# A Mamba block on one core: its causal convolution and u*D as diagonal products on TensorE, its gating as one VectorE operation per chunk, and its step-size functions dealt out over four states

## Time and profile before

| | |
|---|---|
| time, median of 3 runs | 2332.41 us (2330.38 to 2333.96) |
| time of the profiled execution | 2330.47 us |
| span of the profiled execution | 2328.7 us |
| busy over the span | PE 1908.6, DVE 1461.4, ACT 886.2, POOL 614.1 us |
| first scan of the Mamba block starts | 206.59 us from the span's start |
| gating of units 0, 1, 2 and 3 ends | 328.5, 444.3, 564.5 and 672.1 us |
| unit 1 (328.5 to 444.3): busy | PE 86.91, DVE 99.21, ACT 66.10, POOL 71.97 us, granted clock 0.84 |

### The profile page before, as it was taken

How to read it: one execution, slowest core, us unless ns; L and a number is a source line. 1 busy time by engine, 2 the same in 40 slices (tenths; PEclk the granted TensorE clock), 3 DMA queues, 4 the chain that set the end, 5 groups by cost and what they waited for, 6 DMA issues and landing times. The chain is left out here.

```text
span 2328.7 us, 35892 instructions
## 1 busy us (share of the span) xinstructions
PE 1908.6 (82%) x13980; PEld 1176.8 (51%) x13980; DVE 1461.4 (63%) x2672; ACT 886.2 (38%) x1388; POOL 614.1 (26%) x489
## 2 busy tenths in 40 slices
PE   5957777776565998694899999999999999984596
PEld 4732232323222554453666667666675666753474
DVE  3754888979965211304777877777777777765232
ACT  3015646454413111002454554545545455440010
POOL 0006575746520000001132322323223132231101
PEclk9976787889785999896999999999999999996798
DMA  6010000000006988403010110110111011001684
GB/s 191 1 35 0 0 0 0 0 0 1 0 0 242 375 341 328 148 10 84 2 35 9 42 42 2 42 42 1 42 43 33 11 42 42 2 1 42 206 253 126
DMA packets 49100, 164.01 MB, mean 70 GB/s; under 512 B 11671, under 2 KB 28363, under 8 KB 40043
## 3 DMA queue, kind: packets, MB, share of 16 engines
q1 hardware_dynamic: 48170, 160.22, 21.6%
q0 software_dynamic: 768, 1.57, 0.2%
HBM read 152.54 MB, written 8.45 MB: 69 GB/s over the span
## 5 line engine op out<-in xcount | busy, mean ns | idle before, releaser
L1792 PE MATMUL enc_g<-s_enc_h1T,s_enc_w 96*128 96x512 f32 x576 | 262.2, 605 | 16.0 <-ACT s_enc_h1T L1622 16.0
L854 DVE TENSOR_TENSOR_SCAN s_mam_state<-mam_da,s_mam_dbu 128x512 f32<-128x512 f32 x192 | 220.7, 1205 | 83.9 <-ACT mam_da L662 51.5
L1579 POOL TENSOR_TENSOR s_enc_var<-s_enc_var,s_enc_neg_half 128x2 f32<-128x2 f32 x96 | 67.2, 700 | 743.3 <-DVE s_enc_var L1916 743.3
L546 POOL TENSOR_TENSOR s_mam_dbu<-s_mam_dtu,s_mam_b 128x1536 f32<-128x1536 f32 x64 | 220.0, 3440 | 152.4 <-DVE s_mam_state L854 147.9
L767 PE MATMUL mam_y<-s_mam_hc,s_kept_ident 128*128 128x512 f32 x384 | 210.2, 691 | 0.5 <-DVE s_mam_hc L860 0.5
L1802 PE MATMUL enc_g<-s_enc_w,s_enc_gT 128*128 128x192 f32 x1152 | 199.6, 330 | 0.9 <-ACT s_enc_gT L1660 0.9
L1868 DVE TENSOR_SCALAR s_enc_kbd<-s_enc_kT,s_kept_head_rows 96x512 f32<-96x512 f32 x192 | 187.0, 1041 | 17.1 <-ACT s_enc_kT L1630 17.1
L662 ACT ACTIVATE mam_da<-s_mam_dt,s_mam_decay 128x480 f32<-128x480 f32 x192 | 124.0, 659 | 182.4 <-DVE s_mam_state L854 179.0
L1802 PEld LDWEIGHTS enc_g<-s_enc_w,s_enc_gT 128*128 128x128 f32 x1152 | 185.9, 190 | 6.0 <-issue 1.7
L1728 PE MATMUL enc_g<-s_enc_hT,s_enc_w_qkv 96*96 96x512 f32 x384 | 172.6, 603 | 19.6 <-ACT s_enc_hT L1622 13.5
L1792 PEld LDWEIGHTS enc_g<-s_enc_h1T,s_enc_w 96*128 96x128 f32 x576 | 106.8, 192 | 146.7 <-issue 146.7
(11 more groups left out here) (336 smaller groups left out, 3436.3 us busy)
## 6 DMA issues: line engine op xcount, KB each, us to landing
s_ffn_w<-ffn_w SPq DMA_DIRECT2D x64, 1152.0 KB, 16.9
s_enc_w<-enc_w SPq DMA_DIRECT2D x24, 576.0 KB, 8.9
s_moe_wi<-moe_wi SPq DMA_DIRECT2D x23, 576.0 KB, 5.3
s_moe_wo<-moe_wo SPq DMA_DIRECT2D x23, 576.0 KB, 4.3
s_tok_x<-x_grid SPq DMA_DIRECT2D x6, 1296.0 KB, 12.4
s_enc_rows<-enc_rows SPq DMA_DIRECT2D x12, 576.0 KB, 6.6
s_enc_w_qkv<-enc_w_qkv SPq DMA_DIRECT2D x12, 432.0 KB, 3.5
s_tok_w_raw<-tok_w SPq DMA_DIRECT2D x3, 960.0 KB
```

What stands on the lines that cost most here:

```text
L546: nc.gpsimd.tensor_tensor(dbu[s % 2][:, :, :], dtu[n % 2][:, :, :], b_sb[s % 2][:, :].unsqueeze(1).broadcast_to([P, CI, HTOK]), ALU.mult). ...
L854: nc.vector.tensor_tensor_scan(state[s % 2][:, c, :], da_bank[q % 2][:, :], dbu[s % 2][:, c, :], 0.0, ALU.mult, ALU.add).then_inc(scanned, 1)
L1792: mm = nc.tensor.matmul(ring.bank(use)[:, :], w_1[f // 2 % 2][:, j, m * P:(m + 1) * P], h1T[:, j, :], start=(j == 0), stop=(j == 1))
```

```diff
@@ -416,7 +416,7 @@
         dbu = [sb(f"mam_dbu{i}", [P, CI, HTOK]) for i in range(2)]
         state = [sb(f"mam_state{i}", [P, CI, HTOK]) for i in range(2)]
         hc = [sb(f"mam_hc{i}", [P, CI, HTOK]) for i in range(2)]
-        yv = sb("mam_y_full", [P, CI, HTOK])
+        taps = sb("mam_taps", [P, CI, 5, P])
         sumT = sb("mam_sumT", [HD2, 2, HTOK])
         res = sb("mam_res", [P, HT, D])
         bn = sb("mam_bn", [P, HT, 8])
...
@@ -428,26 +428,29 @@
         c_bank = bank("mam_c_ps")
         y_bank = [bank(f"mam_y{i}") for i in range(3)]
 
-        C_AT, BURST_AT, PROJ_AT, DT_AT, Z_AT = {2: 0, 3: 1, 4: 2}, 6, 7, {8: 0, 9: 1, 10: 2}, {11: 0, 12: 1, 13: 2}
-        CONV_AT, MID_AT, LOW_AT, SUM_AT = {3: 0, 4: 1, 5: 2}, 10, 12, {5: 0, 7: 1}
+        CONV_AT = {1: (("c", 0), ("c", 1)), 2: (("v", 0),), 3: (("c", 2),), 4: (("v", 1),), 5: (("v", 2),)}
+        BURST_AT, PROJ_AT, DT_AT, Z_AT = 6, 7, {8: 0, 9: 1, 10: 2}, {13: 0, 14: 1, 15: 2}
+        MID_AT, LOW_AT, SUM_AT, XT_AT = 10, 12, {5: 0, 7: 1}, 14
+        PARTS_AT = {8: ((0, "abs"), (0, "relu"), (0, "exp"), (0, "one")), 9: ((1, "abs"), (1, "relu"), (0, "ln"), (0, "less")),
+                    10: ((2, "abs"), (2, "relu"), (1, "exp"), (1, "one")), 11: ((1, "ln"), (1, "less"), (2, "exp"), (2, "one")),
+                    12: ((2, "ln"), (2, "less"))}
         POOL_AT = {9: ("rest", ), 10: ("less0", "more0"), 11: ("low", "size0"), 12: ("less1", "drive0"), 13: ("more1", "size1"),
                    14: ("less2", "drive1"), 15: ("more2", "size2", "drive2")}
 
         def uses(n, k):
             m, out = n + 1, []
             if m < N:
-                if k == 0 and m % 2 == 0:
-                    out += [("xT", m, i) for i in range(2)]
-                if k == 1:
+                if k == 0:
                     out += [("xd", m, i) for i in range(2)]
-                if k in C_AT:
-                    out += [("c", m, C_AT[k])]
+                out += [(name, m, c) for name, c in CONV_AT.get(k, ())]
                 if k == PROJ_AT:
                     out += [("proj", m, 0)]
                 if k in DT_AT:
                     out += [("dt", m, DT_AT[k])]
                 if k in Z_AT:
                     out += [("z", m, Z_AT[k])]
+            if k == XT_AT and n % 2 == 0 and n + 2 < N:
+                out += [("xT", n + 2, i) for i in range(2)]
             if n == 2 and k in SUM_AT:
                 out += [("sum", 0, SUM_AT[k])]
             if n == 3 and k in (1, 2):
...
@@ -455,7 +458,9 @@
             return out
 
         plan = [("xT", 0, m) for m in range(2)]
-        plan += [(name, 0, m) for name, count in (("xd", 2), ("c", CI), ("proj", 1), ("dt", CI), ("z", CI)) for m in range(count)]
+        first = [(name, 0, i) for name, i in (("c", 0), ("c", 1), ("v", 0), ("c", 2), ("v", 1), ("v", 2))]
+        plan += [("xd", 0, m) for m in range(2)] + first
+        plan += [(name, 0, m) for name, count in (("proj", 1), ("dt", CI), ("z", CI)) for m in range(count)]
         plan += [("b", 0, 0), ("b", 0, 1)]
         for s in range(N * NS):
             plan += [("b", 0, s + 2)] if s + 2 < N * NS else []
...
@@ -500,6 +505,10 @@
             for i in range(2):
                 nc.gpsimd.memset(plus_minus[:, i:i + 1], 1.0 - 2.0 * i).then_inc(setup, 1)
             pool.wait_ge(setup, 5)
+            pool.wait_ge(w_sem[0], 64)
+            for c in range(CI):
+                for k, at in enumerate((0, 1, 2, 3, 6)):
+                    nc.gpsimd.tensor_tensor(taps[:, c, k, :], kept.ident[:, :], cst[:, c, at:at + 1].broadcast_to([P, P]), ALU.mult).then_inc(taps_ready, 1)
 
             def rest_of(m):
                 pool.wait_ge(top_ready, m + 1)
...
@@ -585,16 +594,12 @@
                 elif name == "xd":
                     ins = nc.scalar.activation(xd[:, i, :], src[0:HD2, :], ACT.Identity, bias=b_bm[:, 2 * (m % 2) + i:2 * (m % 2) + i + 1])
                 elif name == "c":
-                    if i == 0 and m:
-                        act.wait_ge(conv_ready, CI * m)
                     x_t = xpad[:, i, :, 3:PAD] if m % 2 == 0 else xpad[:, i, :, PAD - 1:2:-1]
-                    nc.scalar.copy(x_t, by_image(src[:, :])).then_inc(ring.free(use), 1)
-                    ring.wait_read(act, use)
+                    ins = nc.scalar.copy(x_t, by_image(src[:, :]))
+                elif name == "v":
                     if i == 0 and m:
                         act.wait_ge(dt_ready, CI * m)
-                    nc.scalar.activation(by_image(conv[:, i, :]), xpad[:, i, :, 0:SEQ], ACT.Identity, bias=cst[:, i, 4:5],
-                                         scale=cst[:, i, 0:1]).then_inc(conv_first, 1)
-                    return
+                    ins = nc.scalar.activation(conv[:, i, :], src[:, :], ACT.Identity, bias=cst[:, i, 4:5])
                 elif name == "z":
                     ins = nc.scalar.copy(gate[m % 3][:, i, :], src[:, :])
                 elif name == "proj":
...
@@ -617,19 +622,25 @@
                     return
                 ins.then_inc(ring.free(use), 1)
 
-            def softplus_parts(m, c):
-                use = ("dt", m, c)
-                ring.wait_full(act, use)
-                if m:
-                    act.wait_ge(dt_ready, CI * m)
-                if m >= 2:
-                    act.wait_ge(da_ready, CI * NS * (m - 1))
-                step(nc.scalar.activation(dte[:, c, :], ring.bank(use)[:, :], ACT.Abs, bias=cst[:, c, 5:6]))
-                nc.scalar.activation(dt[m % 2][:, c, :], ring.bank(use)[:, :], ACT.Relu, bias=cst[:, c, 5:6]).then_inc(ring.free(use), 1)
-                step(nc.scalar.activation(dte[:, c, :], dte[:, c, :], ACT.Exp, scale=-1.0))
-                step(nc.scalar.activation(conv[:, c, :], dte[:, c, :], ACT.Identity, bias=plus_minus[:, 0:1]))
-                step(nc.scalar.activation(dt1[:, c, :], conv[:, c, :], ACT.Ln))
-                nc.scalar.activation(conv[:, c, :], conv[:, c, :], ACT.Identity, bias=plus_minus[:, 1:2]).then_inc(parts_ready, 1)
+            def softplus_part(m, c, what):
+                use, x = ("dt", m, c), ring.bank(("dt", m, c))[:, :]
+                if what == "abs":
+                    ring.wait_full(act, use)
+                    if m:
+                        act.wait_ge(dt_ready, CI * m)
+                    step(nc.scalar.activation(dte[:, c, :], x, ACT.Abs, bias=cst[:, c, 5:6]))
+                elif what == "relu":
+                    if m >= 2:
+                        act.wait_ge(da_ready, CI * NS * (m - 1))
+                    nc.scalar.activation(dt[m % 2][:, c, :], x, ACT.Relu, bias=cst[:, c, 5:6]).then_inc(ring.free(use), 1)
+                elif what == "exp":
+                    step(nc.scalar.activation(dte[:, c, :], dte[:, c, :], ACT.Exp, scale=-1.0))
+                elif what == "one":
+                    step(nc.scalar.activation(conv[:, c, :], dte[:, c, :], ACT.Identity, bias=plus_minus[:, 0:1]))
+                elif what == "ln":
+                    step(nc.scalar.activation(dt1[:, c, :], conv[:, c, :], ACT.Ln))
+                else:
+                    nc.scalar.activation(conv[:, c, :], conv[:, c, :], ACT.Identity, bias=plus_minus[:, 1:2]).then_inc(parts_ready, 1)
 
             def mid_of(m):
                 act.wait_ge(rest_ready, m + 1)
...
@@ -643,7 +654,7 @@
 
             def silu_u(m):
                 for c in range(CI):
-                    act.wait_ge(conv_ready, CI * m + c + 1)
+                    ring.wait_read(act, ("v", m, c))
                     nc.scalar.activation(u[m % 2][:, c, :], conv[:, c, :], ACT.Silu).then_inc(u_ready, 1)
 
             def silu_z(m):
...
@@ -667,14 +678,14 @@
             nc.scalar.mul(decay[:, :, :], decay[:, :, :], -1.0).then_inc(decay_ready, 1)
             act.wait_ge(decay_ready, 1)
             act.wait_ge(setup, 5)
-            for name, count in (("xT", 2), ("xd", 2), ("c", CI)):
-                for i in range(count):
-                    evacuate((name, 0, i))
+            for use in [(name, 0, i) for name in ("xT", "xd") for i in range(2)] + first:
+                evacuate(use)
             silu_u(0)
             evacuate(("proj", 0, 0))
             nc.scalar.preload_act_table_set("natural_log_exp_and_others")
             for c in range(CI):
-                softplus_parts(0, c)
+                for what in ("abs", "relu", "exp", "one", "ln", "less"):
+                    softplus_part(0, c, what)
                 if c == 0:
                     mid_of(0)
             low_third(0)
...
@@ -697,10 +708,11 @@
                     mid_of(n + 1)
                 if n + 1 < N and k == LOW_AT:
                     low_third(n + 1)
+                if n + 1 < N:
+                    for c, what in PARTS_AT.get(k, ()):
+                        softplus_part(n + 1, c, what)
                 for use in uses(n, k):
-                    if use[0] == "dt":
-                        softplus_parts(use[1], use[2])
-                    elif use[0] != "out":
```

(56 more changed lines are left out.)

## The result

The changed kernel takes 2302.07 us (median of 4, 2299.33 to 2305.26), the kernel before 2331.76 us: a ratio of 0.9874 (95% interval 0.9862 to 0.9886), 30 us faster. The forecast was 2304 us.

The account below looks back on a forecast made before the run. In units 0 to 2 VectorE was taken to bound the Mamba block, TensorE close behind. Savings 36 + 9 + 9 less losses 26 + 5 + 3 gave 20 us, plus 8 from the clock, about 28: 2304 us, from 2284 to 2324.

Parts of the forecast that it names:

- The convolution: Units 0 to 2: nine convolutions removed from VectorE, 36 us, all on the path.
- 26 us given back by TensorE: States 0 to 5: TensorE takes over the path, giving back about 10 us a unit, 30 less some 4 of slack.
- the loss ahead of the first unit: Ahead of the first unit: 24 more TensorE records cost 10 us; VectorE's convolutions ended about 5 after channel products; 5 lost.
- The way by which the forecast could have failed: States 0 to 5: TensorE at the low clock, 65 us a unit instead of 56, about 2345 us; no chance given.
- the 44: States 0 to 5: TensorE's summed work at full clock, about 44 us, where VectorE needs 33.
- The 56 us: States 0 to 5: time a unit that the low-clock case sets against its own 65 us.
- u*D and the gating: VectorE: twelve u*D operations of 0.74 us removed, 9 us, nearly all on the path.
- The step-size functions: Four functions a state instead of six: decay wait 2.1 to 0.8 us, 9 in all; GpSimd's last states give back 3.
- The clock: TensorE's fuller load should lift its clock and shorten what is left of its waits, for another 8 us.

## Why the forecast of the time held though its parts did not

The change was forecast to take 28 us off 2332 and took 30. That the two agree is luck in good part: the sum had nothing for a part that measured 17 us, and 5 us for the convolution, which measured none.

**Main cause.** The 30 us come from three parts, and the convolution is none of them. With the convolution alone put back on VectorE in all four units the kernel takes 2301.1 us, no more than the changed kernel's 2302.1. With u*D alone put back it takes 2314.1 us (12 more), with the step-size functions in a row again 2309.4 (7 more), and the kernel before with nothing but the new places of the next unit's pieces takes 2316.2 (17 less than 2332.9). The three add up to 36 us where 30 were measured; each has an interval of about 4 us either way, so what overlap there is between them stays open. Each of the three also holds some us of stretches whose code did not change, at the block's end and in the stage behind it (under the clock, below).

**The convolution: 5 us net forecast, none measured.** It was put down as 36 us off VectorE, against 26 us given back by TensorE in states 0 to 5 and 5 us ahead of the first unit. Within the units this was right in size: against the kernel with the convolution on VectorE, states 0 to 5 of three units are 12.7 us shorter and states 6 to 15 2.9 longer, 10 in all. The mechanism was as forecast too: TensorE takes over the path there. In unit 1 it was busy for 36.8 of the 39.4 us of states 0 to 5, and VectorE waited 3.1, 0.8 and 1.2 us for decays that ScalarE could write only after draining TensorE's sum. With one product instead of four per chunk for units 1 to 3 (three taps left out) the kernel fell to 2290.9 us, 11 less, so the products themselves are a good part of the price, though not all.

The term that was too small is the loss ahead of the first unit: 9.7 us instead of 5. Nine VectorE operations (6.8 us) that ran beside the channel products became twelve TensorE products (10.6 us) that queue with them on one engine: from the first channel product to the last convolution written it took 16.5 us instead of 10.5. The forecast had allowed about that. It had not allowed for ScalarE, whose table load (1.28 us) and first two of three silu had run beside VectorE's convolution and now came behind the last sum: 3.0 us from there to the last silu instead of 0.7. With only the first unit's convolution put back on VectorE the kernel took 2295.4 us, 6 to 10 less than the changed kernel.

The way by which the forecast could have failed, TensorE at the low clock in states 0 to 5 and 2345 us, did not come about. The clock was 1.00 in these states of unit 1, and they took 39.4 us, less than the 44 that the forecast had added up for TensorE at the full clock. The 56 us that it names for these states beside the 65 do not come out of that sum.

**The new places: the step that was missing.** The forecast gave them no term. They are 17 us by the medians, of which the traces place 10 in the block and 5 in the stage behind it. In the kernel before, the x products for the next unit stood in state 1 and the scans of states 2 and 3 of unit 1 waited 2.33 and 1.27 us behind them and the channel products, while VectorE's gating in state 0 left TensorE idle for 4.6 us; at the start of unit 1 the gating in turn waited 2.30 us for products that TensorE did after transposes. With only the order changed states 1 and 2 of that unit fell from 7.56 and 6.51 to 5.15 us each, which is VectorE's own time. All of this stood in the timeline of the kernel before.

**u*D and the gating: right in kind, undersized.** Forecast 9 us for the twelve operations taken off VectorE, measured 12, with 2.9 of the output product in it. With u*D back on VectorE state 0 of units 1, 2 and 3 takes 10.3 us instead of 6.95, and the gating behind unit 3 is 2.4 us longer (4.2 against 1.9). The removed operations of 0.74 us account for 2.2 of each. The other 1.1 us of the 3.3 is mostly in the gating operation itself, which had both inputs in SBUF: the first of three took 1.67 us beside GpSimd's drive against 0.69 for the next. With y read from PSUM the three take 1.88 us together. The Trainium skill, SBUF — State Buffer, section "SBUF: two separate sides", has VectorE operations with two SBUF inputs and GpSimd operations that read SBUF hold one port pair in turn, each for a whole instruction. The trace agrees: the long operation ends 0.55 us after GpSimd's.

**The step-size functions: about right.** They are dealt out over five states, 8 to 12, and not over the four of the title. Forecast 9 us less 3 given back by GpSimd, measured 7: 3.4 of it in states 6 to 15, 1.1 in states 0 to 5 and 1.7 at the block's end, where no code differs. In unit 1 the waits for decays in these states fell to at most 1.9 us, and a wait of 2.3 us for GpSimd's drive stands at the unit's end, where it is 0.75 with the functions in a row.

**The clock: right in direction.** Forecast 8 us, as shorter waits. TensorE's granted clock in units 0, 1 and 2 rose from 0.83, 0.84 and 0.89 to 0.91, 0.93 and 0.95, and in the first 38 us of unit 1 it was 1.00, the full 2.4 GHz. The Trainium skill, TensorE: Matmul & The Clock Gate, section "What's actually happening", calls the throttled state the default, which activity releases; the trace agrees: the states with the added products had 1.00, and the same states had 0.82 with the convolution back on VectorE. The only part that the traces price is behind the units, where the forecast had not looked. The 24 records of the output product took 10.5 us instead of 13.4, and the stage behind the block, whose code is the same, took 271.1 instead of 277.4 us. There the clock was 0.96 in a stretch of 20 us in which it had been 0.67:

```profile
743.50:763.50 20.00, 20.00 (x123) 7.43 (x123) 2.50 (x5) 2.43 (x3) 0.00 (x0) 0.67 0.53 191
```

is the kernel before (length, busy time of TensorE, its loads, VectorE, ScalarE and GpSimd, then clock and DMA), and the changed kernel has, 40 to 60 us from that stage's first load as well:

```profile
717.10:737.10 20.00, 20.00 (x173) 9.25 (x170) 4.58 (x10) 3.24 (x4) 0.00 (x0) 0.96 0.78 292
```

The six kernels with a part undone, left out or alone had between 0.84 and 0.96 there and 271 to 274 us for the stage. Every one of them ran faster in the block, but what makes the clock rise earlier in a stage that does the same work was not tried, so this share, 3 to 6 us of each difference to the kernel before, is measured and not explained.

## What to carry to other kernels

Count what an operation delays, on its own engine and through the program order of the engines that drain it, before moving it to an engine with "room": here 36 us taken from the engine that set the pace were worth nothing, since TensorE was busy for 36 of 46 us in states 0 to 5 of unit 1 even without the convolution, and ahead of the first unit the convolution had run beside other work and then no longer did. Before changing operations, look for pieces of preparation that stand in a crowded step next to a step in which their engines idle: moving four of them, with no arithmetic changed, was worth 17 us, at least 10 of them in the block. An edit that bundles several things is to be taken apart by undoing one at a time, for the difference between two traces put 20 us on the wrong one.

## What the runs showed of the hardware that was not expected

- In these traces a VectorE operation with two SBUF inputs that starts while GpSimd works on 128x1536 elements ends only after it. The first of the three operations of a convolution took 2.46 us and the other two 1.54 together. So the group's mean is 1332 ns in the units, and ahead of them, where GpSimd is idle, nine took 6.80 us, 0.755 each. Of the 36 us of convolution in the units an estimated 27 x 0.755 = 20 are work and 16 are waiting, and a busy VectorE in the page hides them. In the kernel before, in unit 1, VectorE's operation ends at 350.22 us, 0.55 after GpSimd's:

```profile
346.23 3.44 POOL L546 TENSOR_TENSOR s_mam_dbu<-s_mam_dtu,s_mam_b 128x1536 f32<-128x1536 f32 x1 [3.06 <-DVE s_mam_state L854]
...
347.76 2.46 DVE L842 SCALAR_TENSOR_TENSOR s_mam_conv<-s_mam_xpad,s_mam_channel,s_mam_conv 128x512 f32<-128x512 f32 x1
```

- A kernel with less work for TensorE had a longer wait in one place. With one tap of four its clock in the first 30 us of unit 2 was 0.89 instead of 1.00, four records of a channel product took 3.78 us instead of 1.98, and a wait of 0.51 us became 2.31. What lowered the clock there was not tried.
